# Low-rank rows copied by GpSimd through memory, constant signs, and another order at the end of a shared layer

### What does this kernel compute?

```python
x = x + einsum('bsi,boi->bso', x, weight0[itok_B_3_7])                    # own weight per batch
x = x + einsum('bti,io->bto', x, W1) + b1 \
      + 2.0 * einsum('btr,bro->bto', einsum('bti,bir->btr', x, A1[ids]), B1[ids])   # rank 16
x = x + einsum('bsi,oi->bso', x, W2) + b2 \
      + einsum('bsi,bio->bso', x, 2 * mask - 1) * coeff[:, None, None]    # int32 mask per batch
x = x + einsum('bsd,od->bso', x, W3) + b3 \
      + einsum('bsr,bor->bso', einsum('bsd,brd->bsr', x, A3[ids]), B3[ids])         # rank 16
```

### What was edited?

The 32 copies per shared layer leave SyncE's queue. GpSimd writes the 128 split rows to a scratch tensor in memory, and when this has landed it issues eight copies of 256 KB back into `lora_b`; in the masked layers these stand between its last base loads. The sign becomes `2 * mask - 1` with constants, and the coefficient moves into VectorE's addition. In the second group the loads of high parts are issued three units behind those of low parts, instead of right after each. In TensorE's order the low-rank products of block (1, 2) go ahead of the products S4, and those of block (2, 1) follow the first S4 product. At the end of layer 1 ScalarE's and VectorE's lists are interleaved anew. The last four stores are issued by SyncE.

```diff
+LORA_ORDER = [(1, 1), (1, 2), (2, 2), (2, 1)]
...
+        kept_b = nc.dram_tensor("kept_b", [2 * QUAD * RANK, D], F32, kind="Internal").ap()
...
-            def copy_lora(g, layer, b):
-
-                sp.wait_ge(lora_b_split, shared_layer(g, layer) + 1)
-                for h in range(2):
-                    src = lora_h[h * QUAD * RANK + b * RANK:h * QUAD * RANK + (b + 1) * RANK, :].bitcast(F32)
-                    for c in range(COPIES):
-                        at = (h * COPIES + c) * RANK
-                        sp.dma_start(lora_b[at:at + RANK, b * D:(b + 1) * D].bitcast(F32), src).then_inc(
-                            lora_b_ready, 16)
...
-                    sp.wait_ge(units_done, u - HI + 1)
-                    sp.dma_start(hi_slot(u).bitcast(F32), kept_hi[layer // 2][i, :, :]).then_inc(hi_loaded[u % HI], 16)
+
+            def load_shared_hi(g, layer, i):
+                u = unit(g, layer, i)
+                sp.wait_ge(units_done, u - HI + 1)
+                sp.dma_start(hi_slot(u).bitcast(F32), kept_hi[layer // 2][i, :, :]).then_inc(hi_loaded[u % HI], 16)
...
-                    if i >= OWN - QUAD:
-                        copy_lora(g, 1, i - (OWN - QUAD))
                 for i in range(PRODUCTS):
                     load_shared(g, 1, i, w1)
+                    if g and i >= RAW - HI:
+                        load_shared_hi(g, 1, i - (RAW - HI))
                 for i in range(OWN):
                     load_mask(g, i)
+                    if g and i < RAW - HI:
+                        load_shared_hi(g, 1, PRODUCTS - (RAW - HI) + i)
...
+            half, j = FINISHED[3]
+            for m in M_ORDER:
+                o = HT * (half - 1) + m
+                sp.wait_ge(sum_done, sum_at(GROUPS - 1, 3, (half, j), m))
+                sp.dma_start(out[((GROUPS - 1) * HALVES + j - 1) * OT + o, :, :], val_tile(o, j - 1)).then_inc(
+                    last_stored, 16)
+            sp.wait_ge(last_stored, 16 * HT)
...
+            def keep_lora(g, layer):
+                pool.wait_ge(lora_b_split, shared_layer(g, layer) + 1)
+                pool.dma_start(kept_b[:, :], lora_h[:, :].bitcast(F32)).then_inc(lora_b_kept, 16)
+
+            def copy_lora(g, layer):
+
+                pool.wait_ge(lora_b_kept, 16 * (shared_layer(g, layer) + 1))
+                for q in range(2 * COPIES):
+                    h = q // COPIES
+                    src = kept_b[h * QUAD * RANK:(h + 1) * QUAD * RANK, :].rearrange("(b r) n -> r b n", b=QUAD)
+                    dst = lora_b[q * RANK:(q + 1) * RANK, :].bitcast(F32).rearrange("r (b n) -> r b n", b=QUAD)
+                    pool.dma_start(dst, src).then_inc(lora_b_ready, 16)
+
+            def masked_weights(g, first):
+                for w in range(first, TILES):
+                    load_w2(g, w)
+                    if w == TILES - 3:
+                        keep_lora(g, 3)
+                    if w == TILES - 2:
+                        copy_lora(g, 3)
...
+            keep_lora(0, 1)
+            copy_lora(0, 1)
             for i in range(PRODUCTS):
...
-                nc.scalar.activation(raw_slot(u), raw_slot(u).bitcast(I32), ACT.Identity,
-                                     scale=coeff_two[:, at:at + 1],
-                                     bias=coeff_neg[:, at:at + 1]).then_inc(sign_ready, 1)
+                nc.scalar.activation(raw_slot(u), raw_slot(u).bitcast(I32), ACT.Copy,
+                                     scale=2.0, bias=-1.0).then_inc(sign_ready, 1)
...
-                tt(raw_slot(u), raw_slot(u), aux_slot(w % AUX), ALU.add).then_inc(merged, 1)
+                nc.vector.scalar_tensor_tensor(
+                    raw_slot(u), raw_slot(u), coeff_sb[:, batch:batch + 1],
+                    aux_slot(w % AUX), ALU.mult, ALU.add).then_inc(merged, 1)
...
+                if (half, j) == (1, 2):
+
+                    i = AT["S4", m // 2]
+                    if m % 2:
+                        dve.wait_ge(units_done, unit(g, layer, i) + 1)
+                    else:
+                        dve.wait_ge(half_done, PRODUCTS * shared_layer(g, layer) + i + 1)
...
-                finish_and_split(g, layer, HT, 2 * HT)
...
+                merge(g, 0)
+                merge(g, 1)
+                finish_sum(g, layer, HT)
+                finish_sum(g, layer, HT + 1)
+                sum_lo(g, HT)
+                finish_sum(g, layer, HT + 2)
+                sum_lo(g, HT + 1)
+                finish_sum(g, layer, HT + 3)
+                sum_lo(g, HT + 2)
+                merge(g, 2)
+                sum_lo(g, HT + 3)
...
                 for m in M_ORDER:
                     begun("S1", m)
+                    low_rank_out(m, 1, b[m])
+                for m in M_ORDER:
                     product(g, layer, "S4", m, b[m], (2, 2), False, True)
-                    if m == 3:
+                    if m == M_ORDER[0]:
                         for later in M_ORDER:
                             begun("S3", later)
                             low_rank_out(HT + later, 1, a[later])
-                for m in M_ORDER:
-                    low_rank_out(m, 1, b[m])
```

More of the change, by code:

```diff
@@ L173, in build @@
         coeff_sb = sb("coeff_sb", [P, BATCHES], F32)
-        coeff_two = sb("coeff_two", [P, BATCHES], F32)
-        coeff_neg = sb("coeff_neg", [P, BATCHES], F32)
         ids_sb = sb("ids_sb", [1, GROUPS * 3 * QUAD], I32)
@@ L198, in build @@
         stored = [sem(f"stored{t}") for t in range(TILES)]
+        last_stored = sem("last_stored")
         lora_loaded = sem("lora_loaded")
@@ L224, in build @@
         lora_b_split = sem("lora_b_split")
+        lora_b_kept = sem("lora_b_kept")
         lora_b_ready = sem("lora_b_ready")
-        coeff_ready = sem("coeff_ready")
         lora_ready = sem("lora_ready")
@@ L378, in _ @@
                         load_lora(g, 1, a1, lb1)
-                    if i >= OWN - QUAD:
-                        copy_lora(g, 1, i - (OWN - QUAD))
                 for i in range(PRODUCTS):
                     load_shared(g, 1, i, w1)
+                    if g and i >= RAW - HI:
+                        load_shared_hi(g, 1, i - (RAW - HI))
                 for i in range(OWN):
                     load_mask(g, i)
+                    if g and i < RAW - HI:
+                        load_shared_hi(g, 1, PRODUCTS - (RAW - HI) + i)
                     if i == OWN // 2 - 4:
                         load_lora(g, 3, a3, lb3)
-                    if i >= OWN - QUAD:
-                        copy_lora(g, 3, i - (OWN - QUAD))
                 for i in range(PRODUCTS):
                     load_shared(g, 3, i, w3)
+                    if g and i >= RAW - HI:
+                        load_shared_hi(g, 3, i - (RAW - HI))
                     if g + 1 < GROUPS:
@@ L402, in _ @@
                     load_next(g, AT["S3", 0], 2, 0)
+                else:
+                    for i in range(PRODUCTS - (RAW - HI), PRODUCTS):
+                        load_shared_hi(g, 3, i)
+            half, j = FINISHED[3]
[5 more added lines that the diff above has]
+            sp.wait_ge(last_stored, 16 * HT)
             for t in range(TILES):
-                sp.wait_ge(stored[t], 16 * GROUPS)
+                last = t in [tile_at(0, HT + m) for m in M_ORDER]
+                sp.wait_ge(stored[t], 16 * (GROUPS - 1 if last else GROUPS))
         @block.gpsimd
@@ L466, in _ @@
                 spill(1, i)
-            for w in range(AUX, TILES):
-                load_w2(0, w)
+            masked_weights(0, AUX)
             after = {AT["S1", 0]: (1, 1), AT["S4", 1]: (2, 2), AT["A22", 1]: (1, 2)}
@@ L484, in _ @@
                 reload(0, (2, 1), n)
-            for w in range(TILES):
-                load_w2(1, w)
-            for c in FINISHED:
+            keep_lora(1, 1)
+            copy_lora(1, 1)
+            masked_weights(1, 0)
+            for c in FINISHED[:3]:
                 for n in range(HT):
@@ L525, in sign @@
                 act_e.wait_ge(raw_loaded[u % RAW], 16 * (u // RAW + 1))
-                j, b = 1 - i // (OWN // 2), i % PAIR
-                at = QUAD * g + PAIR * j + b
-                nc.scalar.activation(raw_slot(u), raw_slot(u).bitcast(I32), ACT.Identity,
-                                     scale=coeff_two[:, at:at + 1],
-                                     bias=coeff_neg[:, at:at + 1]).then_inc(sign_ready, 1)
+                nc.scalar.activation(raw_slot(u), raw_slot(u).bitcast(I32), ACT.Copy,
+                                     scale=2.0, bias=-1.0).then_inc(sign_ready, 1)
             def merged_weight(g, i):
@@ L603, in product_hi @@
                 act_e.wait_ge(h_summed, n + 1)
-                act_e.wait_ge(lora_b_ready, 16 * 2 * COPIES * QUAD * (shared_layer(g, layer) + 1))
+                act_e.wait_ge(lora_b_ready, 16 * 2 * COPIES * (shared_layer(g, layer) + 1))
                 b = bank_sets(layer)[1]
@@ L689, in shared @@
                         next_weights(g, layer, 9)
+                    if n == 2 and layer == 1:
```

(83 more changed lines are left out.)

### Where does the old version spend its time?

How to read it: one execution, slowest core, us unless ns; L and a number is a source line. 1 busy time by engine, 2 the same in 40 slices (tenths; PEclk the granted TensorE clock), 3 DMA queues, 4 the chain that set the end, 5 groups by cost and what they waited for, 6 DMA issues and landing times.

```text
span 788.4 us, 12090 instructions
## 1 busy us (share of the span) xinstructions
PE 733.4 (93%) x4800; PEld 675.4 (86%) x4800; DVE 515.8 (65%) x577; ACT 415.0 (53%) x504; POOL 83.7 (11%) x161
## 2 busy tenths in 40 slices
PE   2999979999899988999999998999988999699995
PEld 2999968788899977888899998888878999688884
DVE  3876549966799966993848674570379887547012
ACT  4655336454599955644335452432349897543210
POOL 1111002031010101131430000000000010001012
PEclk9999999999999998999999999999999999799998
DMA  8999789498578879879999567645546877864532
GB/s 316 344 320 325 222 261 399 169 351 289 176 239 313 279 175 315 345 269 392 372 393 334 188 174 202 266 148 180 205 164 196 296 257 207 243 214 161 213 134 106
DMA packets 63706, 200.12 MB, mean 254 GB/s; under 512 B 9106, under 2 KB 15250, under 8 KB 63650
## 3 DMA queue, kind: packets, MB, share of 16 engines
q1 hardware_dynamic: 43522, 130.05, 50.1%
q0 software_dynamic: 18976, 67.20, 23.3%
q10 hardware_dynamic: 1152, 2.10, 0.8%
HBM read 148.98 MB, written 41.94 MB: 242 GB/s over the span
## 4 chain that ended last, share of the span: by engine, by line
PE 55%; DVE 11%; DMA 11%; SPq 9%; ACT 8%; issue 6%; POOL 0%; POOLq 0%; ACTq 0%; DVEq 0%
PE bank L1037 17%; PE bank L1038 17%; PE bank L1039 17%; SPq L327 6%; ACT w_lo_f L528 4%; ACT w_hi L497 3%; DVE w_lo L748 3%; DMA kept_w<-aux 3%; PE bank L1097 3%; DVE w_lo_f L793 2%; DMA w_lo_f<-mask_dram 2%; DMA aux<-kept_w 2%; DMA w_lo_f<-w_dram 2%; PE bank L1104 1%; DMA aux<-w_dram 1%
## 5 line engine op out<-in xcount | busy, mean ns | idle before, releaser
L1037 PE MATMUL bank<-act,w_hi 128*128 128x256 f32 (+1 forms) x1472 | 471.9, 321 | 44.9 <-DVE w_lo L748 41.0
L1038 PE MATMUL bank<-act,w_hi 128*128 128x256 f32 (+1 forms) x1472 | 469.9, 319 | 0.0
L1039 PE MATMUL bank<-act,w_lo 128*128 128x256 f32 (+1 forms) x1472 | 469.3, 319 | 0.0
L1037 PEld LDWEIGHTS bank<-act,w_hi 128*128 128x128 f32 x1472 | 286.4, 195 | 63.9 <-DVE w_lo L748 27.3
L1039 PEld LDWEIGHTS bank<-act,w_lo 128*128 128x128 f32 x1472 | 286.1, 194 | 17.7
L1038 PEld LDWEIGHTS bank<-act,w_hi 128*128 128x128 f32 x1472 | 286.6, 195 | 15.9
L748 DVE TENSOR_TENSOR w_lo<-w_lo_f,w_hi 128x1024 fp32r<-128x1024 f32 x148 | 180.4, 1221 | 83.3 <-ACT w_hi L497 83.0
L497 ACT ACTIVATE w_hi<-w_lo_f 128x1024 fp32r<-128x1024 f32 x148 | 155.6, 1052 | 116.1 <-PE bank L1039 46.6
L793 DVE TENSOR_TENSOR w_lo_f<-w_lo_f,aux 128x1024 f32<-128x1024 f32 x64 | 78.1, 1221 | 58.4 <-ACT w_lo_f L528 54.7
L494 ACT ACTIVATE val<-bank,bias 128x512 f32<-128x512 f32 x96 | 64.1, 680 | 92.3 <-PE bank L1039 92.3
L497 ACT ACTIVATE act<-val 128x512 fp32r<-128x512 f32 x112 | 69.7, 627 | 49.3 <-DVE val L871 29.6
(11 more groups left out here) (38 smaller groups left out, 241.9 us busy)
## 6 DMA issues: line engine op xcount, KB each, us to landing
w_lo_f<-w_dram SPq DMA_DIRECT2D x92, 512.0 KB, 6.4
w_lo_f<-mask_dram SPq DMA_DIRECT2D x64, 512.0 KB, 4.6
aux<-kept_w POOLq DMA_DIRECT2D x32, 512.0 KB, 4.8
kept_hi<-w_hi POOLq DMA_DIRECT2D x28, 512.0 KB, 6.9
kept_lo<-w_lo POOLq DMA_DIRECT2D x28, 512.0 KB, 8.2
w_lo<-kept_lo SPq DMA_DIRECT2D x28, 512.0 KB, 4.7
w_hi<-kept_hi SPq DMA_DIRECT2D x28, 512.0 KB, 3.6
lora_b<-lora_h SPq DMA_DIRECT2D x128, 64.0 KB, 3.0
```

The costliest lines, as they stand in the source:

```text
L1037: nc.tensor.matmul(dst, lhs_hi, moving_hi, start=start, stop=False, skip_group_check=more)
L1038: nc.tensor.matmul(dst, lhs_hi, moving_lo, start=False, stop=False, skip_group_check=more)
L1039: return nc.tensor.matmul(dst, lhs_lo, moving_hi, start=False, stop=stop, skip_group_check=more)
```

### What were the times without the change?

| what | before |
|---|---|
| time, median of 3 runs | 790.29 us (789.18 to 790.74) |
| the profiled execution's own time | 790.24 us |
| span of the profiled execution | 788.4 us |
| TensorE matmuls busy | 733.4 us (93%) |
| VectorE busy / ScalarE busy | 515.8 us (65%) / 415.0 us (53%) |
| low-rank copies on SyncE's queue | 128 of 64 KB, landing in 3.0 us (median) |
| masked-base loads on GpSimd's queue | 32 of 512 KB, landing in 4.8 us (median) |
| sign of one mask unit on ScalarE (L528) | 1231 ns, 64 times |
| addition of the base on VectorE (L793) | 1221 ns, 64 times |
| TensorE waiting for the low part of a weight (L748) | 41.0 us in 13 waits, the longest 14.3 us at the start |

### Did it help?

Slower: a run takes 2.7% more time than it did.

The changed kernel takes 810.98 us as the median of 4 runs (809.4 to 813.28), beside 789.75 us before on the same chip: a ratio of 1.027, with a 95% interval of 1.024 to 1.030. The change costs 21 us. The profiled execution took 811.78 us, its span is 810.0 us, and TensorE's matmuls are busy for 730.9 us (90%). The number of matmuls is the same, so the time came as waits. Times of runs from here on are medians over fast runs: left out are runs more than 1.5% above the fastest of the same kernel (three of ten with the wide load in place, four of ten with that load behind the last base load, one of twelve with the new order alone; over all runs these three medians are 794.18, 793.39 and 783.71 us, and the expectations name the first two).

A forecast was written before the change was run, and what follows sets the result against it. TensorE was taken as busy nearly throughout, so gains lie in its idle time and low granted clock. Terms 13.5 + 5 + 1.5 = 20 us gave 770 us, range 763 to 780.

The forecast's parts named there:

- the copies on SyncE cost time at the ends of the own-weight layers: Ends of three own-weight layers: 32 low-rank copies hold SyncE's queue for 19 us; removing them gives 13.5 us in all.
- The step that failed: Masked layers: eight larger copies before GpSimd's last masked-base load, which landed in 4.8 us before, only keep the gain partial.
- 3.5 and 6 us back at the two masked layers: Ends of the two masked layers, each with the low-clock stretch that follows: 3.5 us back at one, 6 at the other.
- The way to a slower kernel that was named: Masked layers: base load behind 2 MB of copies stalls VectorE 10 us more each than stalls removed; about 796 us; slower 0.06.
- gains elsewhere: Outside the masked layers: 4 us at the first own-weight layer end, 5 at shared-layer boundaries, 1.5 at the final store.
- the last stores by SyncE: End of the program, final store issued at 781.14 us, span ending at 788.4: SyncE as issuer brings 1.5 us.
- The boundary at the end of the first shared layer: Earlier mask loads, moved low-rank products and new split order give 4 us in the second group, 1 in the first.

### Why was the prediction wrong?

The change made the kernel slower by 2.7% (811.0 us against 789.8, interval of the ratio 1.024 to 1.030), where 770 us was forecast. The main cause is the move of the low-rank copies to GpSimd: alone on the old kernel it costs 3.7% (816.7 us), and with only the copies put back on SyncE the rest of the change gains 1.1% (780.4 us). Point by point:

- The forecast said that the copies on SyncE cost time at the ends of the own-weight layers, and put their removal at 4 us at the first of them. TensorE's idle time there did go, 38.00 of 38 us busy against 32.89 before. But the next 27 us lost more than that, 7.8 us idle against 1.8: the store of a high part behind the copies on GpSimd's queue took 24.04 us, ScalarE stood 12.3 us for it, and the first low-rank product came late.
- The step that failed is the cost put on eight copies ahead of the last masked-base load on GpSimd's queue. The forecast took it only as a reason to expect less than the full gain: it still counted 3.5 and 6 us back at the two masked layers, with 4.8 us as the time of such a load. In the changed kernel this load took 22.2 and 25.5 us, after a trip of the rows to memory (6.2 and 6.1 us) and the issue of the copies (4.0 us) for which it also stood back. TensorE was idle for 18.9 and 22.8 us at the two masked layers, where it had 6.8 and 7.5 before. What was counted was the time in which the copies hold the issuing queue (19 us on SyncE); what had to be counted was the time in which they land (up to 23.5 us, though GpSimd issues them in 4).
- The way to a slower kernel that was named, the base load queued behind 2 MB of copies, is the one that came, at a chance of 6%; its price, 10 us more per masked layer than the stalls removed, was near what came, 12 and 15 us more idle time. Its total of about 796 us was too low: by the forecast's own terms it is 799.5 us (790, and 20 more, less 10.5 of gains elsewhere), and 811 us were measured.
- Not foreseen at all: the copies also slow transfers on other queues. In the changed kernel, 10 us with the copies in flight had the DMA engines busy throughout at 139 GB/s in all, and 10 us after they had landed 411 GB/s. A high part loaded by SyncE took 18.4 us (median 4.7) and TensorE waited 7.6 us for it. When the base load was put ahead of the copies, the kernel took 785.4 us: the masked-layer waits were gone, but there were two waits of 9 us for high parts, and 8.3 us for the first low-rank product.
- Why the copies are slow: it is the shape of the transfers. With the same scratch in memory and the same 2 MB, eight loads of 16 partitions landed after up to 25.0 us and one load over 128 partitions after 10.8 us at most; the kernel took 856.2 us (a single execution) with the first and 790.7 us with the second. While such narrow loads are in flight the engines are busy and move a third of what they move with the wide one (131 against 397 GB/s), which speaks for the 16 partitions. Eight transfers of 128 partitions were not tried, so the number of transfers is not ruled out by a run. Not tried either is whether the trip through memory costs anything by itself.
- The Trainium skill, "SBUF — State Buffer", section "Door 1: The DMA port swizzle", says that the rate of a transfer depends on how many of 16 ports its partitions reach, and gives 104 GB/s for the first 16 partitions, which reach four. By that figure 2 MB written 16 partitions at a time would take an estimated 20 us, and the runs here agree: the slowest of eight landed after 23.5 to 25.0 us beside other traffic, the one transfer over 128 partitions after 8.0 to 11.6.
- Both mends together, the wide load and everything of it behind the last base load, gave 762.1 us, ratio 0.968: about what the forecast had hoped for, and more. With the writes to memory left ahead of the last two base loads it was 787.7 us, ratio 1.002, so order alone, on either side of the memory, decides over some 26 us.
- The smaller gains: the last stores by SyncE were put at 1.5 us and gave 4.6 alone (ratio 0.994). The boundary at the end of the first shared layer was put at 5 us for both groups, and the new order there gave 4 alone (0.995); the later loads of high parts showed no difference when they were put back (0.987 against 0.989). The constant sign was not counted and shows nothing beyond the uncertainty (0.997, interval 0.993 to 1.000).

### What carries over to other kernels?

When a transfer moves from one queue to another, ask when it lands and what stands behind it on the new queue: a load that is needed soon goes ahead of bulk that is needed late. Write many partitions with one transfer rather than a few partitions with many; copying rows four-fold to memory first and loading them wide was cheaper than eight narrow copies (790.7 us against 811.0), though it moves more bytes. And narrow transfers are paid for by their neighbours on other queues as well, so look for their cost in the landing times there, and in stretches where the DMA engines are busy and move little.

### What did the runs show of the hardware?

- With copies into 16 partitions in flight the DMA engines were busy throughout (shares of 0.98 and 1.02) and moved 131 and 139 GB/s; with one load over 128 partitions in flight they moved 397 GB/s at a share of 1.00.
- Three loads of 512 KB on SyncE's queue took 17.3 to 18.4 us, against a median of 4.7 to 4.8 us, where eight copies into 16 partitions each were in flight from GpSimd's queue for part of the time. In the kernels with the wide load the slowest load of a high part took 9.8 to 15.0 us, and 9.2 in the kernel before.
- The end of the program is nearer to the last addition when SyncE issues the last four stores: 2.5 us to the end of the span against 7.6. Landing does not explain it. The last six stores that GpSimd issued in the kernel before landed in 2.3 us (median; 3.0 at most), the four by SyncE, with only this changed, in 2.4. GpSimd's last store was issued at 781.1 us and so had landed by some 784.2, and the span ended at 788.4; what fills these 4 us is not shown.
- ScalarE's sign of a 128x1024 unit takes 1231 ns with scale and bias from per-partition operands (function Identity) and 1045 with constants (function Copy). The Trainium skill, "ScalarE: Activation LUTs", section "What ACT_TABLE_LOAD costs", gives about 93 ns for each such operand; the trace agrees, with 186 ns for two.
